# Spreading the slot roots with two split diagonals instead of one fp32 diagonal

**Profiler page.** How to read it: one execution, slowest core, us unless ns; L and a number is a source line. 1 busy time by engine, 2 the same in 40 slices (tenths; PEclk the granted TensorE clock), 3 DMA queues, 4 the chain that set the end, 5 groups by cost and what they waited for, 6 DMA issues and landing times. The chain is left out here.

```text
span 999.9 us, 22829 instructions
## 1 busy us (share of the span) xinstructions
PE 931.0 (93%) x7535; PEld 784.5 (78%) x7535; DVE 730.7 (73%) x2201; ACT 518.5 (52%) x1498; POOL 465.3 (47%) x640
## 2 busy tenths in 40 slices
PE   3999999999999999988999999999999995499997
PEld 3788888888888788976888898998988983266664
DVE  3889999999998675875566777777776677544552
ACT  1888888888888677644333434333444324012111
POOL 8677776777675468764022222122312212345432
PEclk9999999999999899998999999999999995699999
DMA  9301001000100112328100013400000007411110
GB/s 265 106 25 31 20 19 37 20 19 20 36 3 3 42 53 77 93 57 256 34 1 1 1 30 96 124 7 13 19 1 1 1 1 265 141 36 41 38 35 7
DMA packets 39540, 51.90 MB, mean 52 GB/s; under 512 B 6027, under 2 KB 35488, under 8 KB 39426
## 3 DMA queue, kind: packets, MB, share of 16 engines
q1 hardware_dynamic: 37410, 45.82, 14.7%
q0 software_dynamic: 2016, 4.64, 1.7%
HBM read 46.74 MB, written 4.62 MB: 51 GB/s over the span
## 5 line engine op out<-in xcount | busy, mean ns | idle before, releaser
L626 ACT ACTIVATE cx<-cT,nmax 112x375 f32<-112x375 f32 x256 | 153.3, 601 | 10.8 <-DVE nmax L822 8.4
L814 DVE CUSTOM_DVE_ANT_0 cT<-ps,maskf 112x375 f32<-112x375 f32 x256 | 128.1, 542 | 8.1 <-PE ps L341 7.3
L2061 POOL TENSOR_TENSOR tr<-hT,wihT 128x448 f32<-128x448 f32 x24 | 27.6, 1149 | 217.3 <-ACT wihT L1745 217.3
L354 PE MATMUL pt<-ident,cx 112*125 112x112 f32 x768 | 123.0, 284 | 3.2 <-ACT cx L626 1.5
L354 PEld LDWEIGHTS pt<-ident,cx 112*125 112x125 f32 x768 | 100.9, 188 | 26.5 <-issue 17.1
L1718 ACT ACTIVATE e<-pc,nb,kr 125x112 f32<-125x112 f32 x144 | 62.0, 442 | 53.4 <-DVE nb L1828 53.4
L2242 PE MATMUL e_ph<-e_up,e_xT 128*128 x168 | 80.8, 606 | 1.7 <-DVE e_xT L2464 1.7
L2340 ACT ACTIVATE e_th<-e_ph 128x512 f32<-128x512 f32 x21 | 12.5, 597 | 112.4 <-PE e_ph L2242 112.4
L1588 PEld LDWEIGHTS pc<-qT,cT 128*125 128x125 f32 x576 | 68.2, 189 | 3.3 <-ACT e L1718 1.2
L940 DVE SCALAR_TENSOR_TENSOR x_ext<-ps,gates,x_ext 112x256 f32<-112x256 f32 x128 | 52.8, 477 | 24.6 <-PE ps L516 24.4
L1599 PE MATMUL pu<-cx,e 125*112 125x257 f32 x288 | 69.7, 382 | 0.4
(11 more groups left out here) (347 smaller groups left out, 2738.7 us busy)
## 6 DMA issues: line engine op xcount, KB each, us to landing
e_up<-in_up_dram SPq DMA_DIRECT2D x8, 1024.0 KB, 14.0
ctxT<-in_ctxT_dram SPq DMA_DIRECT2D x16, 375.0 KB, 3.1
cx<-in_ctx_dram SPq DMA_DIRECT2D x48, 125.0 KB
cT<-in_ctxT_dram SPq DMA_DIRECT2D x16, 375.0 KB
rows<-in_ctx_dram SPq DMA_DIRECT2D x12, 375.0 KB
down<-in_down_dram SPq DMA_DIRECT2D x8, 512.0 KB, 7.0
down<-in_w_dram SPq DMA_DIRECT2D x2, 1024.0 KB, 11.9
x_rows<-x_ext SPq DMA_DIRECT2D x4, 455.0 KB, 3.4
```

What stands on the lines that cost most here:

```text
L354: m = pe.transpose(pt[:KP, j % 2, kt * S:(kt + 1) * S], ex[:, i % RING, kt * KP:(kt + 1) * KP], ident[:S, :S])
L626: act.activation(ex[:, i % RING, :], sm[:, i % RING, :], ACT.Exp, bias=nmax[par][:, i % H:i % H + 1], accum_out=esum[par][:, h:h + 1]).the ...
L814: dve.tensor_tensor_reduce(sm[:, i % RING, :], ps[:S, j, 0:KEYS], maskf[par][:], 1.0, -3.4028234e38, ALU.mult, ALU.max, mx[par][:, i % H:i ...
```

**Starting point.**

| | before |
|---|---|
| time, median of 3 executions | 1001.05 us (1000.88 to 1002.46) |
| the profiled execution's time | 1001.69 us |
| its span | 999.9 us |
| TensorE products busy | 931.0 us (93%) |
| TensorE weight loads busy | 784.5 us (78%) |
| VectorE busy | 730.7 us (73%) |
| ScalarE busy | 518.5 us (52%) |
| GpSimd busy | 465.3 us (47%) |
| mean granted clock of TensorE | 0.971 of full speed |

**Task.**

```python
def rmsnorm(x, w, eps=1e-06):
    return x * jax.lax.rsqrt(jnp.mean(x * x, axis=-1, keepdims=True) + eps) * w
...
Pn = rmsnorm(P, input_norm_w)
k_proj = Pn @ Wk.T
v_proj = Pn @ Wv.T
for _ in range(NUM_ITERS):                      # 3
    sn = rmsnorm(slots, slot_norm_w)
    q_proj = sn @ Wq.T
    scores = jnp.einsum('bkd,bmd->bkm', q_proj, k_proj) * SCALE
    attn = jax.nn.softmax(scores, axis=-2)
    attn = attn / (jnp.sum(attn, axis=-1, keepdims=True) + EPS)
    updates = jnp.einsum('bkm,bmd->bkd', attn, v_proj)
    slots = gru_cell(updates, slots, gru_wih, gru_whh, gru_bih, gru_bhh)
```

**Patch.** The diagonal is split into a high and a low part, both fp32r. For each part VectorE first makes the four roots of the part (112x4) and then the wide diagonal (112x448), and TensorE adds two fp32r products in one bank of PSUM in place of one fp32 product. The matrix of ones gets an fp32r copy, made once by GpSimd, for which TensorE waits at the start of the stage. The buffer of the squares goes; they are put in the buffer of the queries, and ScalarE's square waits for the scores that read it last.

```diff
-    hsq = sb("hsq", [P, DC, GN])
+    diags = [sb(f"diag_{part}", [S, GN], F32R) for part in ("hi", "lo")]
+    halves = [sb(f"root_{part}", [S, GB], F32R) for part in ("hi", "lo")]
+    ones_r = sb("ones_r", [S, P], F32R)
     ms, rinv = sb("ms", [S, GB]), sb("rinv", [S, GB])
-    qT = sb("qT3", [P, DC, GN])
+    qT = hsq = sb("qT3", [P, DC, GN])
...
-    diag = wk[:].rearrange("p c d -> p (c d)")[:S, 0:GN]
...
             out = begin_q("rb", 0, n)
-            pe.wait_ge(dg_up, n + 1)
-            pe.matmul(out[:, 0:GN], ones[:S, :], diag, start=True, stop=True).then_inc(pq_pe, 1)
+            for j, part in enumerate(diags):
+                pe.wait_ge(dg_up, 4 * n + 2 * j + 2)
+                m = pe.matmul(out[:, 0:GN], ones_r[:, :], part[:, :], start=(j == 0), stop=(j == 1))
+            m.then_inc(pq_pe, 1)
...
-        pe.wait_ge(made, 3)
+        pe.wait_ge(made, 4)
...
             act.wait_ge(h_up, DC * (n - 2) + c + 1)
+            act.wait_ge(s_pe, GB * n)
...
-            dve.tensor_tensor(diag.rearrange("s (j q) -> s j q", j=GB), ident[:S, :S].unsqueeze(1).to_broadcast([S, GB, S]),
-                              root.unsqueeze(2).to_broadcast([S, GB, S]), ALU.mult).then_inc(dg_up, 1)
+            for j, (part, wide) in enumerate(zip(halves, diags)):
+                if j == 0:
+                    dve.tensor_copy(part[:, :], root).then_inc(dg_up, 1)
+                else:
+                    dve.tensor_tensor(part[:, :], root, halves[0][:, :].bitcast(F32), ALU.subtract).then_inc(dg_up, 1)
+                dve.wait_ge(dg_up, 4 * n + 2 * j + 1)
+                dve.tensor_tensor(wide[:, :].rearrange("s (j q) -> s j q", j=GB), ident[:S, :S].unsqueeze(1).to_broadcast([S, GB, S]),
+                                  part[:, :].bitcast(F32).unsqueeze(2).to_broadcast([S, GB, S]), ALU.mult).then_inc(dg_up, 1)
...
-            pool.wait_ge(dg_up, n)
+            pool.wait_ge(dg_up, 4 * n)
...
         pool.wait_ge(made, 3)
+        pool.tensor_copy(ones_r[:, :], ones[:S, :]).then_inc(made, 1)
```

**After the run.** New time over old: 0.9974, so close to no change.

The kernel after takes 998.81 us, median of 17 executions (996.62 to 1000.26), against 1001.05 us for the kernel before (17 executions, 999.98 to 1003.36). The ratio is 0.9974 with a 95% interval of 0.9967 to 0.9982: faster by 0.26%, or 1.8 to 3.3 us by the interval. In a second, later comparison the medians were 999.22 and 1002.67 us, a ratio of 0.9963 (0.9950 to 0.9977). The change makes the kernel faster; the two comparisons put the size at 2.2 and 3.5 us.

The account below looks back on a forecast made before the run. The prediction took TensorE to bound the slot stage: 1001.05 us, less 4.2 of product time, plus 0.5 of stalls and 0.4 in the first unit, gave 997.7 us, range 996.4 to 1000.1.

Parts of the forecast that it names:

- TensorE's saving: Slot stage, root spread: two fp32r products take 0.41 us instead of about 0.76; 0.35 less per unit, 4.2 over twelve.
- The wait for the low diagonal: Slot stage, eight later units: TensorE stalls 0 to 0.15 us in each, about 0.5 us in all.
- What holds VectorE: Later units: wide high diagonal beside GpSimd's two h_lo subtractions, ending at 541.45 to 541.7; low one 0.8 to 0.9 later.
- The forecast way to end slower: Later units: GpSimd holds both wide diagonals and small operations, eight times 1.0 us against 4.2 saved, 1004 us; slower 0.05.
- The first unit: Slot stage's first unit, already waited for by 1.2 us: its longer chain loses some 0.4 us once.
- The squares in the query buffer: Slot stage: squares wait for scores that are long done, so nothing changes there.
- The sum: Whole kernel: 1001.05 - 4.2 + 0.5 + 0.4 = 997.7 us, the slot stage's saving reaching the end nearly whole.

**Why the prediction came near, and which parts of it missed.**

The main cause of the gain is that TensorE, which bounds the slot stage, holds its array for two fp32r products of 448 columns instead of one fp32 product. From the start of the spread to the start of the second product behind it the time went from 0.96 to 0.67 us (0.63 where nothing is waited for). With the fp32 product put back alone and both diagonals still made, the kernel took 1005.16 us beside 1002.34 for the one before, and its slot stage was 6.7 us longer than that of the changed kernel. Of the 6.7 about 4 are the longer product, and most of the rest is waiting, as one product has to wait for both wide diagonals. With the low product left out the slot stage became 2.6 us shorter than that of the changed kernel, for 2.5 us of array time.

Point by point:

- **TensorE's saving, forecast at 0.35 us in each of twelve units.** Right in kind and nearly in size: the distances give 0.33 where nothing is waited for, and 0.29 where the low diagonal is. Over the stretch that holds eleven of the spreads it comes to 3.0 to 3.1 us between profiles that both had the collision described below (six or seven times before, eight after), and to 3.6 to 3.8 between profiles that both had none.
- **The wait for the low diagonal, forecast at 0 to 0.15 us in eight units.** Right: 0.07 each, by the distance between the low product and the next.
- **What holds VectorE.** The wide high diagonal was expected to stand beside GpSimd's two subtractions. It was the new small cast ahead of it that did: 2.23 us for four columns. The wide operations behind it ran in 0.62 to 0.63. The forecast way to end slower, GpSimd holding both wide diagonals at 1.0 us in each of eight units, didn't come; only in the first unit was one held (1.53 us). Its time of 1004 us was also added up wrongly: 1001.05 - 4.2 + 8 times 1.0 is 1004.9.
- **The first unit, forecast to lose 0.4 us by a longer chain of diagonals.** The number is near and the path is wrong, so this is luck. The first query product starts 7.53 us into the stage (454.57 - 447.04) against 7.12 before (453.83 - 446.71), and between second profiles of the two kernels the difference is 0.64. But what it waits for last, in both kernels, is GpSimd's `h_lo` subtractions: it starts 0.15 us after they end. They took 2.60 us in place of 2.26, beside the wide low diagonal that VectorE now makes at that moment. With the low product left out, which ends TensorE's wait for that diagonal, the query product still started at 7.40.
- **The squares in the query buffer, forecast to change nothing.** No wait for the scores shows in the trace: ScalarE was idle before its squares for 15.7 us before and 15.2 after, all of it until the state was there. A kernel with the change but a buffer of its own for the squares wasn't measured, so this is read and not tested.
- **The sum, 997.7 us, against 998.81 measured.** The step that missed is the one that took the saving to pass whole from the slot stage into the time, with everything outside it the same. The profiled slot stage lost 4.5 us, more than the 3.3 that the forecast took off, the last stage took 1.2 longer with nothing changed in it, and the medians differ by only 2.2. Two things that the sum didn't have stand between, and in the profiled pair they have opposite signs and about the same size, so that the nearness to the sum is in part luck.

The first is a collision that was already in the profile of before: VectorE's scaling of `er` (three columns of softmax reciprocals) starts 0.01 to 0.03 us behind GpSimd's 448-column subtraction `tr` and takes either 0.15 us or, held until that one ends, 1.15. The long case came seven times in the profile of before and never in the first of after, which put about a microsecond into the difference of the profiles. Moving that piece one place earlier in the kernel before took 0.9 to 1.0 us off the stretch that holds eleven of the spreads. It is not a property of the change: another profile of the changed kernel had it eight times and was 1.6 us longer there.

The second is the granted clock. On one chip 18 of 34 executions of the kernel before stood at a mean clock of 0.970 to 0.973 and took 1001.41 us; the other 16 stood at 0.966 to 0.968 and took 1002.74. Of 17 executions of the changed kernel in the first comparison 16 stood at 0.965 to 0.968. In the profiled pair the last stage was 1.2 us longer with nothing changed in it, and TensorE was at 0.50 of its clock where before it had been at 1.00. On a second chip, at the same mean clock of 0.967 or 0.968, the two kernels were 3.5 us apart (999.37 and 1002.90, four executions each), within the 3.0 to 3.8 of the stretch that holds eleven of the spreads. Compared so, the forecast of 3.3 us was close. The first comparison has a clock for only one execution of the kernel before, so that its smaller difference is owed to the clock is likely and not shown. Open too is whether the change itself makes the higher clock rarer. On the second chip 5 of 9 executions of before had 0.971 or more and 1 of 5 of after, which leans the same way as the first comparison and is too few to settle. The early grant in the last stage came in two of three profiles of the kernel before (one of them with `er`'s scaling moved) and in none of five of the changed kernel and its variants, which leans the same way too.

**What to carry to other kernels.**

Where TensorE is busy without a gap, the distance between the starts of its products prices an edit well: here 0.96 us against 0.63, and over eleven uses the stage became 3.6 to 3.8 us shorter where no collision differed, while VectorE made a second wide diagonal (0.62 us) in every unit and TensorE waited 0.07 us for it in eight. Splitting one product in two also lets the first part start before the second operand is awaited; against one product that had to wait for both diagonals that was worth another quarter of a microsecond in each later unit. A unit at the start of a stage is a case of its own: what a product waits for last there can be another engine's work, and is read from the row of that product. Where a gain of 0.3% is in question, set stages side by side from their start, and compare executions at the same mean clock, before explaining what is left of the difference.

**What the runs showed of the hardware.**

- A cast of four columns on VectorE took 2.23 us beside two GpSimd subtractions (2.27 us for the two), and 0.14 when alone. It started 0.07 us behind the first of them and ended 0.03 us after the second (540.70 and 540.67), so it got through only when both were done. The size of the VectorE operation was not what set its cost there. In the same stretch a reciprocal with one input ran in 0.15 us while GpSimd was busy (558.39 in the kernel after).
- VectorE's operation on 125x3, whose recorded start lay 0.01 to 0.03 us behind that of a 448-column GpSimd operation, took 0.15 or 1.15 us, in the same kernel in different executions. At 0.02 us both came. GpSimd's operation took 1.18 or 1.19 us beside the short one and 1.15 or 1.16 beside the long one. Each long one cost the period about 0.2 us.
- One kernel's executions had TensorE at 1.00 or at 0.57 of its clock from 338 to 346 us, in the middle of work that was the same in both, and the stage behind it started 2.1 us later with the lower one.
